# A transformer kernel whose opening is rearranged: weights packed at launch, the first layer norm in two groups, the first gate products moved ahead

## The edit

The launcher lays out the float weights transposed in one array, the integer weights transposed in another, and the small vectors and the output biases in two more, so the 23 inputs become 5. In the kernel the PE transposes of weights, and their copies on ACT are gone, and 6 loads of weights and vectors stand where there were 29. The layer norm's statistics, square root and inversion run for tiles 0 to 7, then for tiles 8 to 31. All 12 gate and up products of chunks 0 and 1 come ahead of the turning of chunks 2 to 7 (before: 4 products, between them). The four down pieces of chunk 0 come ahead of the score steps. The copies into `v_all` come ahead of `split_q` for chunks 0 and 1. The second layer's weights are cast and differenced after score step 4.

```diff
-            act.wait_ge(stats_step, 2 * NT + 1)
-            nc.scalar.activation(rstd[:, :], vare[:, :], ACT.Sqrt).then_inc(std_ready, 1)
-            for g in range((NW + 3) // 4):
-                n = min(4, NW - 4 * g)
-                act.wait_ge(w_turned, g + 1)
-                nc.scalar.copy(wT[:, 4 * g:4 * g + n, :], ps[:, g % 2, 0:n * D].rearrange("p (n d) -> p n d", d=D)
-                               ).then_inc(w_ready, 1)
+            act.dma_start(wT[:, 0:W_O0, :], wf_in[:, 0:W_O0, :]).then_inc(wf_loaded[0], 16)
+            act.dma_start(w_int[:, 0:9, :], wi_in[:, 0:9, :]).then_inc(wi_loaded[0], 16)
+            act.dma_start(cols[:, 0:8], vec_in).then_inc(vec_loaded, 16)
+            act.dma_start(bo_b[:, :, :], bo_in.partition_broadcast(P)).then_inc(bo_loaded, 16)
+            act.dma_start(wT[:, W_O0:7, :], wf_in[:, W_O0:7, :]).then_inc(wf_loaded[1], 16)
+            act.dma_start(w_int[:, 9:18, :], wi_in[:, 9:18, :]).then_inc(wi_loaded[1], 16)
+            def std0(n):
+                lo, hi = LN_GROUPS[n]
+                act.wait_ge(stats_step[n], 2 * (hi - lo) + 1)
+                nc.scalar.activation(rstd[:, lo:hi], vare[:, lo:hi], ACT.Sqrt).then_inc(std_ready, 1)
+            std0(0)
...
-            for c in range(NC):
+            def take_xnT0(c):
                 act.wait_ge(x_turned, c + 1)
                 nc.scalar.copy(xnT[:, c * CH:(c + 1) * CH], ps[:, 2 + c % 2, :]).then_inc(xnT_ready, 1)
-                if c % 2 and c // 2 in range(1, 1 + EARLY):
-                    silu_and_up(0, c // 2 - 1, c // 2 - 1, silu0, up0)
+            for c in range(EARLY):
+                take_xnT0(c)
+            for n in range(EARLY * BLK):
+                if n == BLK:
+                    std0(1)
+                silu_and_up(0, n, n, silu0, up0)
+            for c in range(EARLY, NC):
+                take_xnT0(c)
...
+            statistics0(0)
+            normalise0(0)
+            cast_weights(0)
+            statistics0(1)
+            normalise0(1)
...
-            for c in range(2):
-                for step in range(4):
-                    split_q(dve, c, step)
             dve.wait_ge(v_ones, 3)
             for h in range(2):
                 dve.wait_ge(v_turned, h + 1)
...
+            for c in range(2):
+                for step in range(4):
+                    split_q(dve, c, step)
...
             for a in range(START_A):
                 max_step(a, a)
+                if a == 4:
+                    cast_weights(1)
+                    subtract_pairs()
...
-            for g in range((NW + 3) // 4):
-                if g == 1:
-                    pe.wait_ge(w_cast, 1)
-                wait(pe, w_ready, g - 1)
-                for n in range(4 * g, min(4 * g + 4, NW)):
-                    last = turn(ps[:, g % 2, (n % 4) * D:(n % 4 + 1) * D], w_nat[:, n, :])
-                last.then_inc(w_turned, 1)
...
+            for c in range(EARLY):
+                turn_xn0(c)
+            pe.wait_ge(w_cast, 1)
+            for c in range(EARLY):
+                pe.wait_ge(xnT_ready, c + 1)
+                for r in range(2 * BLK):
+                    swiglu0((2 * BLK + TPC) * c + r)
+            for c in range(EARLY, NC):
+                turn_xn0(c)
...
-            for n in range(2 * EARLY, PIECES_FIRST):
+            pe.wait_ge(v_all_ready, 8)
+            for n in range((2 * BLK + TPC) * EARLY - TPC, PIECES_FIRST):
                 swiglu0(n)
...
-PIECES_FIRST = 16
+PIECES_FIRST = 20
+LN_GROUPS = ((0, 2 * TPC), (2 * TPC, NT))
```

More of the change, by code:

```diff
@@ L60, with build @@
 ARENA = 44 * CH
-W_Q0, W_O0, W_Q1, W_K1, W_V1, W_O1, W_KV0 = range(7)
+W_Q0, W_KV0, W_O0, W_Q1, W_K1, W_V1, W_O1 = range(7)
 W_GATE, W_UP, W_DOWN = (7, 16), (10, 19), (13, 22)
 NW = 25
-def build(nc, x_in, Wq0, bq0, Wk0, Wv0, bv0, Wo0, bo0, wg0, wu0, wd0,
-          Wq1, bq1, Wk1, bk1, Wv1, bv1, Wo1, bo1, beta1, wg1, wu1, wd1, out):
+def build(nc, x_in, wf_in, wi_in, vec_in, bo_in, out):
     ctx = ExitStack()
@@ L147, in build @@
         int_words = part(18 * D)
-        w_nat = nat_words.rearrange("p (n d) -> p n d", d=D)
         w_int = int_words.bitcast(I32).rearrange("p (n d) -> p n d", d=D)
@@ L183, in build @@
         x_loaded = [sem(f"x_loaded{n}") for n in range(NC)]
-        w_loaded = sem("w_loaded")
-        wi_loaded = sem("wi_loaded")
-        small_loaded = sem("small_loaded")
+        wf_loaded = [sem(f"wf_loaded{n}") for n in range(2)]
+        wi_loaded = [sem(f"wi_loaded{n}") for n in range(2)]
+        vec_loaded = sem("vec_loaded")
+        bo_loaded = sem("bo_loaded")
         kb_ones = sem("kb_ones")
-        wz_ready = sem("wz_ready")
         w_cast = sem("w_cast")
-        w_turned = sem("w_turned")
-        w_ready = sem("w_ready")
         wdiff_ready = sem("wdiff_ready")
@@ L195, in build @@
         x_biased = sem("x_biased")
-        stats_step = sem("stats_step")
+        stats_step = [sem(f"stats_step{n}") for n in range(2)]
         std_ready = sem("std_ready")
@@ L559, in _ @@
             nc.gpsimd.memset(pair[:, :], 0.0).then_inc(consts_ready, 1)
[L561 to L576, removed]
             nc.gpsimd.memset(v_all[:, :, :, :, :], 0.0).then_inc(v_ones, 1)
@@ L580, in _ @@
                 nc.gpsimd.memset(v_all[:, :, :, s, 16 + s:17 + s], 1.0).then_inc(v_ones, 1)
-            pool.wait_ge(small_loaded, 16 * 15)
             pool.wait_ge(consts_ready, 2)
@@ L588, in bias_x @@
             def bias_x(c):
+                pool.wait_ge(bo_loaded, 16)
                 pool.wait_ge(xn_ready, TPC * (c + 1))
@@ L699, in silu_and_up @@
                         nc.scalar.copy(up[:, slot, :], src).then_inc(gu_taken[layer], 1)
-            for c in range(NC):
+            def take_xnT0(c):
                 act.wait_ge(x_turned, c + 1)
                 nc.scalar.copy(xnT[:, c * CH:(c + 1) * CH], ps[:, 2 + c % 2, :]).then_inc(xnT_ready, 1)
-                if c % 2 and c // 2 in range(1, 1 + EARLY):
-                    silu_and_up(0, c // 2 - 1, c // 2 - 1, silu0, up0)
-            act.wait_ge(small_loaded, 16 * 15)
+            for c in range(EARLY):
[6 more added lines that the diff above has]
+                take_xnT0(c)
+            act.wait_ge(vec_loaded, 16)
             for h in range(2):
@@ L726, in _ @@
                 split = c if c > 1 else None
-                for k in range(EARLY if c == 0 else 0, BLK):
+                for k in range(BLK if c >= EARLY else 0):
                     silu_and_up(0, BLK * c + k, (BLK * c + k) % (2 * BLK), silu0, up0)
@@ L812, in _ @@
         def _(dve):
-            nc.vector.memset(w_nat[:, W_KV0, :], 0.0)
-            nc.vector.memset(cols[:, :], 0.0).then_inc(wz_ready, 1)
             def invert_std(r, v, t, s, n):
@@ L827, in invert_std @@
                 dve.wait_ge(s, n + 4)
[L830 to L846, removed]
@@ L847, in _, with statistics0 @@
-            dve.wait_ge(small_loaded, 16 * 15)
-            nc.vector.tensor_scalar(bq0c, bq0c, Q_SCALE, None, ALU.mult).then_inc(bq_scaled, 1)
[L851 to L858, removed]
+            def statistics0(n):
+                lo, hi = LN_GROUPS[n]
+                m = hi - lo
+                for t in range(lo, hi):
+                    if t % TPC == 0:
+                        dve.wait_ge(x_loaded[t // TPC], 16)
+                    nc.vector.bn_stats(stats[:, t, :], xres[:, t, :]).then_inc(stats_step[n], 1)
+                dve.wait_ge(stats_step[n], m)
+                for t in range(lo, hi):
+                    nc.vector.bn_aggr(mv[:, t, :], stats[:, t, :]).then_inc(stats_step[n], 1)
+                dve.wait_ge(stats_step[n], 2 * m)
+                nc.vector.tensor_scalar(vare[:, lo:hi], mv[:, lo:hi, 1], EPS, None, ALU.add).then_inc(stats_step[n], 1)
@@ new lines, in normalise0, with cast_weights @@
+            def normalise0(n):
+                lo, hi = LN_GROUPS[n]
+                dve.wait_ge(std_ready, n + 1)
+                invert_std(rstd[:, lo:hi], vare[:, lo:hi], tmp32[:, lo:hi], stats_step[n], 2 * (hi - lo) + 1)
+                for t in range(lo, hi):
+                    nc.vector.tensor_scalar(xn[:, t, :], xres[:, t, :], mv[:, t, 0:1], rstd[:, t:t + 1],
+                                            ALU.subtract, ALU.mult).then_inc(xn_ready, 1)
+            def cast_weights(n):
+                dve.wait_ge(wi_loaded[n], 16)
+                nc.vector.tensor_scalar(wT[:, 7 + 9 * n:16 + 9 * n, :], w_int[:, 9 * n:9 * n + 9, :], W_SCALE, None,
+                                        ALU.mult).then_inc(w_cast, 1)
@@ new lines, in subtract_pairs @@
+            def subtract_pairs():
+                dve.wait_ge(wf_loaded[1], 16)
+                for n, s in enumerate((W_Q1, W_K1)):
+                    v = wT[:, s, :].rearrange("p (h e) -> p h e", e=2)
+                    t = w_diff[:, n, :]
+                    nc.vector.tensor_tensor(t, v[:, :, 0], v[:, :, 1], ALU.subtract).then_inc(wdiff_ready, 1)
+                    dve.wait_ge(wdiff_ready, 3 * n + 1)
```

(54 more changed lines are left out.)

## What the kernel has to compute

```python
x = L0_attn_hidden_states                      # (4, 1024, 128)
xn = _layernorm(x, axis=-1)
x = x + attn0(xn) + ffn0(xn)
xn = _layernorm(x, axis=-1)
x = x + attn1(xn) + ffn1(xn)

# attn0: 16 query heads of 8, one key and value head, softmax over 1024 keys
q = (xn @ Wq.T + bq) * 8 ** -0.5;  k = xn @ Wk.T;  v = xn @ Wv.T + bv
ctx = softmax(q k^T) v;            return ctx @ Wo.T + bo
# ffn: int32 weights times 1/127, hidden 384
h = silu(xn @ wg.T) * (xn @ wu.T); return h @ wd.T
# attn1: 64 heads of 2, q and k through a softmax of 2, running sums over the sequence
```

## Baseline

| what | before |
|---|---|
| median of 3 runs (lowest to highest) | 926.78 us (913.06 to 931.07) |
| profiled execution, its own time | 910.82 us |
| span of the profile | 909.0 us |
| mean granted clock of PE | 0.968 |
| PE busy | 834.2 us (92%) |
| DVE busy | 724.6 us (80%) |
| ACT busy | 709.8 us (78%) |
| 0 to 20 us: PE busy, transfers | 1.10 us, 84% and 66% of the DMA engines |
| 20 to 50 us: PE busy | 26.1 of 30 us |
| 50 to 120 us: PE busy | 70 of 70 us |
| 140 to 840 us: PE, DVE, ACT busy | 667.1, 599.9, 623.7 us |

### One profiled run, no edit

The page is one execution under the profiler, slowest core; times in us unless marked ns, Lnnn a source line. Parts: engine busy times, 40 slices in busy tenths (PEclk is TensorE's granted clock), DMA queues, the critical chain, the costliest instruction groups (busy, mean ns, idle before and its releaser), DMA issues.

```text
span 909.0 us, 17502 instructions
## 1 busy us (share of the span) xinstructions
PE 834.2 (92%) x7041; PEld 281.4 (31%) x7041; DVE 724.6 (80%) x838; ACT 709.8 (78%) x1283; POOL 183.8 (20%) x181
## 2 busy tenths in 40 slices
PE   1999999999999999999999999999999897788786
PEld 1444443222222222222222222222222223444444
DVE  5645676999999999999999999999994006575565
ACT  1744336999999999999999999999998897565650
POOL 6166660000010010010001001001001005465642
PEclk9999996999999999999999999999999699898998
DMA  6063113123121231223212312123021102010001
GB/s 169 10 125 70 47 42 61 23 46 67 29 70 36 66 75 35 48 69 58 49 36 58 77 30 70 35 64 88 2 48 56 42 1 73 0 36 23 13 12 35
DMA packets 38361, 45.33 MB, mean 50 GB/s; under 512 B 12948, under 2 KB 27812, under 8 KB 36744
## 3 DMA queue, kind: packets, MB, share of 16 engines
q1 hardware_dynamic: 35016, 42.50, 20.7%
q10 hardware_dynamic: 2784, 1.58, 0.7%
q0 software_dynamic: 480, 0.14, 0.1%
HBM read 26.10 MB, written 13.63 MB: 44 GB/s over the span
## 4 chain that ended last, share of the span: by engine, by line
PE 85%; ACT 8%; DVE 3%; issue 1%; DMA 1%; SPq 1%; POOL 0%; DVEq 0%; ACTq 0%
PE ps L1189 32%; PE ps L1175 29%; PE ps L1064 8%; PE ps L1154 5%; PE ps L1081 3%; PE ps L1270 3%; ACT probs L773 2%; ACT qa L748 1%; ACT L697 1%; DMA xres<-_attn_hidden_states_dram 1%; PE ps L1246 1%; PE ps L1272 1%; ACT arena L697 1%; PE ps L1253 1%; PE ps L1242 1%
## 5 line engine op out<-in xcount | busy, mean ns | idle before, releaser
L888 DVE TENSOR_REDUCE negmax<-ps 128x1 f32<-128x1024 f32 x512 | 585.6, 1210 | 48.9 <-PE ps L1154 48.9
L773 ACT ACTIVATE probs<-ps 128x512 f32<-128x512 f32 x1024 | 549.1, 595 | 34.6 <-PE ps L1175 12.9
L1189 PE MATMUL ps<-probs,v_st 128*32 128x256 f32 x4096 | 330.7, 395 | 10.3 <-ACT probs L773 10.3
L1175 PE MATMUL ps<-qb,kb 50*128 50x512 bf16 x1024 | 315.1, 386 | 4.4 <-ACT probs L773 3.6
L1154 PE MATMUL ps<-ka,qa 48*128 48x512 bf16 x1024 | 312.1, 384 | 1.3 <-DVE negmax L888 1.3
L1189 PEld LDWEIGHTS ps<-probs,v_st 128*32 128x32 f32 x4096 | 81.0, 108 | 227.8 <-ACT probs L773 214.6
L1175 PEld LDWEIGHTS ps<-qb,kb 50*128 50x128 bf16 x1024 | 63.7, 93 | 221.7 <-ACT probs L773 209.4
L1064 PE MATMUL ps<-xnT,wT 128*128 128x512 f32 x192 | 96.3, 622 | 13.3 <-ACT arena L697 11.1
L603 POOL TENSOR_TENSOR arena<-arena 128x512 f32<-128x512 f32 x48 | 61.2, 1275 | 152.5 <-ACT arena L699 151.7
L321 POOL CAST nm_parts<-nm_turned 128x32 bf16<-128x32 f32 x15 | 3.1, 209 | 435.0 <-DVE nm_turned L896 435.0
L1154 PEld LDWEIGHTS ps<-ka,qa 48*128 48x128 bf16 x1024 | 58.6, 94 | 25.6 <-DVE negmax L888 18.1
(11 more groups left out here) (115 smaller groups left out, 482.3 us busy)
## 6 DMA issues: line engine op xcount, KB each, us to landing
qa<-q_near SPq DMA_DIRECT2D x16, 256.0 KB, 4.2
qb<-q_near SPq DMA_DIRECT2D x16, 256.0 KB, 4.3
v_st<-arena SPq DMA_DIRECT2D x16, 256.0 KB, 4.1
c_scr<-ctx_raw SPq DMA_DIRECT2D x16, 256.0 KB, 2.0
xres<-_attn_hidden_states_dram SPq DMA_DIRECT2D x8, 256.0 KB, 6.4
q_near<-arena SPq DMA_DIRECT2D x32, 64.0 KB
q_far<-arena SPq DMA_DIRECT2D x32, 64.0 KB
qa<-q_far SPq DMA_DIRECT2D x16, 128.0 KB, 4.2
```

The lines of the kernel that those rows point to most:

```text
L773: nc.scalar.activation(probs[:, g % 2, k, :], ps[:, b_bank(g, k), :], ACT.Exp).then_inc(exp_done, 1)
L888: nc.vector.tensor_reduce(negmax[:, par, h, tt:tt + 1], ps[:, slot:slot + 2, :], AX.XY, ALU.max, negate=True).then_inc(max_taken, 1)
L1175: nc.tensor.matmul(ps[:, b_bank(g, k), :], kb[rows, par, kt * P:(kt + 1) * P], qb[rows, par, 4 * slot + k, :], start=True, stop=True).then ...
L1189: last = nc.tensor.matmul(ps[32 * q:32 * q + 32, 7, cols], v_st[:, par, kt, slot, :], probs[:, g % 2, q, cols], start=(u_g == 0 and half = ...
```

## On the chip

Change in run time: +0.67%.

The changed kernel took 917.76 us (median of 6 runs, 916.16 to 921.97), the kernel before, on the same chip, 912.82 us in its median; the ratio is 1.0067 with a 95% interval of 1.0043 to 1.0090. It is slower by two thirds of a per cent.

A forecast was written before the change was run, and what follows sets the result against it. The opening was bound by DVE and ACT, the score-step start by the last key load, then PE was full. Gains of 3.9 and 3.4 us, less a little for casts, made 7 us off 927: 919 us, range 905 to 929.

The forecast's parts named there:

- a gain of 7 us: Whole kernel: 3.9 us at the score-step start plus 3.4 us from down pieces, casts perhaps giving back a little; under 1%.
- The opening was to end 5.7 us earlier: Opening, on DVE and ACT: projection of k and v starts at about 28.5 us instead of 34.22.
- The rate of 0.26 us a tile: Normalisation in the opening: 0.26 us per tile before, so the second group's 24 tiles take 6.2 us.
- the early activations wait for it: Opening, on ACT: early activations ahead of chunks 2 to 7 are held up while ACT waits for the second square root.
- The v copies ahead of the query splits were to cost 1.67 us: After the projection: v copies delay the query splits, so first query parts are stored only about 3.9 us earlier.
- the key load to set the start of the score steps: Ahead of the score steps: the last key load, not PE, sets their start at about 49.6 us, PE idle before.
- the gain of 3.9 us: First score step: starts at about 49.6 us instead of 53.47, set by the last key load.
- The four down pieces moved ahead of the score steps were to be worth 3.4 us: First score step to main loop, PE full: four down pieces of 0.86 us each now precede it, worth 3.4 us.
- The way to the other side: Before and during score steps: idle PE starts at lower clock, added casts stall first maxima; eats 7 us, about 930 us.

## Review

### Why the prediction was wrong

The prediction said 919 us, from a gain of 7 us on a kernel before at 927 us (7 us off 927 would be 920). The time of the changed kernel, 917.76 us, is near that number, but by luck: two of the three runs of the kernel before that it started from took 927 and 931 us. Against 912.8 us beside it the kernel is slower, and the direction was wrong.

**The main cause.** Moving all 12 gate and up products of the first two chunks to the front made the kernel slower. With these products alone put behind the q projection, and the second square root ahead of them, the kernel took 907.65 us, 10.1 us less than the changed kernel and about 5 us less than the kernel before. About half of those 10 us is a collision: each product brings a GpSimd multiplication of 1.27 us, and three of these and a bias add now ran while the vector engine normalised the second group. With GpSimd's instructions of the two chunks cut to a few columns the normalisation took 6.25 us instead of 10.13, and the kernel 912.36 us, 5.4 us less.

**The opening was to end 5.7 us earlier.** It was said that k and v would be projected at 28.5 us, with 24 tiles normalised in 6.2 us. This is the step that failed: the projection started at 34.80 us, against 34.22 before. The rate of 0.26 us a tile was taken from a trace in which GpSimd was idle, and the change put GpSimd's work beside it, for 3.9 us. The square root waited besides: the prediction had the early activations wait for it, and in the run it waited for them. The scalar engine came to it behind three pairs of activations and then needed a table load of 1.28 us, and the vector engine idled for 1.90 us, where with the products put back it idled for 0.29 us. And TensorE, waiting for tiles, fell to half clock, so that the projection took 3.64 us instead of 1.96. With the products put back the projection did start at 28.28 us, so packed weights and two groups give what was forecast of them.

**The v copies ahead of the query splits were to cost 1.67 us, and the key load to set the start of the score steps.** Both held: the copies took 1.67 us, and the first score step waited 7.7 us for the load. But the start was forecast at 49.6 us and was 56.87 us, 7.3 us later, all of it inherited from the opening: the projection started 6.3 us later than forecast and took 1.7 us longer. The forecast was itself about 0.6 us too late. It let the load land 3.7 us after the end of its issue, at 53.25 us, where the trace counts these 3.7 us from its start (53.01 to 56.74 us in the changed kernel, so 52.9 us before). And it took the gain of 3.9 us off 53.47 us, at which not the load but TensorE's own products had set the start.

**The four down pieces moved ahead of the score steps were to be worth 3.4 us.** They were gone from there, but from the first score step to the main loop it took 94.9 us instead of 90.8. The forecast of this stretch was 87.4 us, and it is 7.5 us over. Even with the gate products put back, where no gap and no low clock stood at its start, it took 89.6 us, so 1.2 of the 3.4 us were left. In the changed kernel the gap left behind by the moved products set the clock to 0.50 until nearly 73 us; with the gap filled, TensorE was 6.1 us ahead at that point. Part of the loss came back at the end of the score steps, where the clock was 0.93 from 130 to 155 us and had been 0.66. The casts of the second layer's weights, placed after score step 4 and again beside GpSimd, took 3.4 us of the vector engine. With them moved ahead of the score steps the best execution took 913.8 us instead of 917.6, but 3.4 us of that lead came from a clock that recovered earlier and about 0.9 us from the casts.

**The way to the other side** named in the prediction, an idle TensorE at a lower clock and the added casts, is what happened behind the opening. It was given 930 us, too much, and had no collision of vector and GpSimd in it. Neither part can be priced alone: with the gap filled by useless products the clock was back, but the casts then stopped TensorE for 2.96 us, 5.4 of the 6.1 us were gone by 84 us, and the lowest time was 917.0 us. With the gap filled and the casts moved it was 913.5 us, only 0.3 us under the 913.8 us with the casts alone moved. These lowest times come from one or two executions each, so gains of this size are read from the profiles and not proved by the times.

What stays open: why the clock recovers at about 66 us in one kernel and 73 us in another behind equal gaps, whether the splits of the first queries ahead of the v copies gain (four of ten such executions took 913.6 to 914.3 us, the others 919 us and more), how it comes to be lower or higher at the end of the score steps, and how much of the 10.1 us, beyond the 5.4 us of the collision, is the earlier square root and how much the closed gap. The traces suggest both. With the products put back the projection started 2.8 us earlier than with GpSimd cut down, which made room for the 12 products ahead of a first score step at the same time (51.5 us), and the score phase was 3.6 us shorter.

### What to carry to other kernels

Before moving work into a stretch where an engine is idle, follow it through all engines: here products for an idle TensorE brought activations that delayed a square root, and GpSimd products that held the vector engine, which was the one on the path. Take the length of an instruction from a stretch in which the same neighbours run, above all for vector work beside GpSimd. And where a load sets the start of a phase, filler work is worth most just ahead of it: moved away, it leaves a gap and a lower clock behind it.

### What the runs showed of the hardware

A float32 normalisation of one 128x128 tile on the vector engine took 334 ns in the median and up to 1358 ns beside GpSimd products of 1270 ns. In all, 24 tiles took 10.13 us, and 6.25 us with GpSimd nearly still. A difference of 128x64 elements took 0.22 us alone and 1.30 us beside GpSimd.

The scalar engine, alternating between Silu and Sqrt, paid 1.28 us for each change of table, with four loads in the first 23 us of the changed kernel. The Trainium skill's page "ScalarE: Activation LUTs", section "What ACT_TABLE_LOAD costs", has 1283 ns for the load itself, which the trace shows too.

The granted clock fell to 0.50 with TensorE waiting for data (7.7 us ahead of the score steps in the changed kernel), and also in the kernel before at the end of the score steps, where TensorE had waited 2.4 us for a maximum. At half clock the score step took 1.01 us instead of 0.54. Behind gaps of 7.7 to 8.0 us the half clock lasted about 16 us in the changed kernel, 9 us with the casts moved and 8 us with GpSimd cut down, with TensorE busy throughout.
